# Order of TensorE's products in steps 1 to 3 of a block: the RNN's products moved from behind the input projection to ahead of it

**Profile.** How to read it: one execution, slowest core, us unless ns; L and a number is a source line. 1 busy time by engine, 2 the same in 40 slices (tenths; PEclk the granted TensorE clock), 3 DMA queues, 4 the chain that set the end, 5 groups by cost and what they waited for, 6 DMA issues and landing times.

```text
span 1766.7 us, 61636 instructions
## 1 busy us (share of the span) xinstructions
PE 1720.7 (97%) x28304; PEld 1622.7 (92%) x28304; DVE 1219.2 (69%) x2695; ACT 750.8 (42%) x1632; POOL 18.9 (1%) x43
## 2 busy tenths in 40 slices
PE   5899999999999999999999999999999999999997
PEld 4899999999999999999999999999999999999996
DVE  8876666666666666666666666666676666666667
ACT  4544444444434444444444344444434444444443
POOL 1000000000000000000000000000000000000000
PEclk9999999999999999999999999999999999999999
DMA  7000000000000000000000000000000000000000
GB/s 277 2 14 26 26 26 7 21 26 26 26 16 12 26 26 26 26 14 14 26 26 26 26 3 26 26 26 26 14 15 26 26 26 26 8 20 26 14 14 26
DMA packets 15044, 48.13 MB, mean 27 GB/s; under 512 B 1344, under 2 KB 1472, under 8 KB 14784
## 3 DMA queue, kind: packets, MB, share of 16 engines
q1 hardware_dynamic: 14640, 44.06, 6.9%
q10 hardware_dynamic: 144, 0.13, 0.0%
HBM read 27.40 MB, written 16.78 MB: 25 GB/s over the span
## 4 chain that ended last, share of the span: by engine, by line
PE 74%; DVE 16%; ACT 7%; issue 2%; DMA 0%; POOL 0%; ACTq 0%; DVEq 0%; POOLq 0%
PE ps_proj L793 39%; PE ps_ig L804 7%; PE ps_fo L804 7%; PE ps_ig L805 4%; PE ps_fo L805 4%; PE ps_rnn L804 3%; DVE x_lo L575 2%; PE ps_ig L808 2%; PE ps_fo L808 2%; PE ps_rnn L805 2%; DVE z_ig L583 2%; DVE z_fo L583 1%; DVE z_lo_ig L580 1%; DVE z_lo_fo L580 1%; PE ps_fo L807 1%
## 5 line engine op out<-in xcount | busy, mean ns | idle before, releaser
L793 PE MATMUL ps_proj<-x_hi,wx_hi 128*128 128x256 f16 x2016 | 550.9, 273 | 26.4 <-DVE wx_lo L539 20.7
L793 PE MATMUL ps_proj<-x_hi,wx_lo 128*128 128x256 f16 x2016 | 550.7, 273 | 0.0
L793 PE MATMUL ps_proj<-x_lo,wx_hi 128*128 128x256 f16 x2016 | 550.7, 273 | 0.0
L804 PE MATMUL ps_ig<-h_parts,wh_hi 128*128 128x128 f16 x3072 | 355.9, 220 | 6.0 <-DVE wh_lo L539 3.9
L804 PE MATMUL ps_fo<-h_parts,wh_hi 128*128 128x128 f16 x3072 | 354.5, 220 | 0.0
L805 PE MATMUL ps_ig<-h_parts,wh_lo 128*128 128x64 f16 x3072 | 352.3, 193 | 0.0
L805 PE MATMUL ps_fo<-h_parts,wh_lo 128*128 128x64 f16 x3072 | 351.1, 193 | 0.0
L804 PEld LDWEIGHTS ps_ig<-h_parts,wh_hi 128*128 128x128 f16 x3072 | 288.2, 98 | 7.3 <-issue 4.1
L804 PEld LDWEIGHTS ps_fo<-h_parts,wh_hi 128*128 128x128 f16 x3072 | 287.6, 98 | 0.2 <-DVE wh_lo L539 0.2
L805 PEld LDWEIGHTS ps_ig<-h_parts,wh_lo 128*128 128x128 f16 x3072 | 274.3, 98 | 0.0
L805 PEld LDWEIGHTS ps_fo<-h_parts,wh_lo 128*128 128x128 f16 x3072 | 273.6, 98 | 0.0
(11 more groups left out here) (115 smaller groups left out, 3436.6 us busy)
## 6 DMA issues: line engine op xcount, KB each, us to landing
xT<-in_x SPq DMA_DIRECT2D x32, 512.0 KB, 3.5
out<-arena SPq DMA_DIRECT2D x32, 512.0 KB, 2.6
arena<-in_Wx SPq DMA_DIRECT2D x5, 1024.0 KB, 9.0
arena<-in_Wh SPq DMA_DIRECT2D x5, 1024.0 KB, 13.9
h0T<-in_h ACTq DMA_DIRECT2D x1, 128.0 KB, 4.6
bias<-in_biases SPq DMA_DIRECT2D x1, 10.0 KB, 11.7
```

What stands on the lines that cost most here:

```text
L793: last = nc.tensor.matmul(result, weights[w][:, k, columns:columns + P], moving(v, k), start=(n == 0), stop=(n == len(terms) - 1))
L804: nc.tensor.matmul(whole, hi, both, start=(k == 0), stop=False)
```

**Old kernel.**

| what | value |
|---|---|
| time, median of 3 runs | 1768.53 us (1768.51 to 1769.22) |
| time of the profiled execution | 1768.45 us |
| span of the profile | 1766.7 us |
| TensorE matmul busy | 1720.7 us, 97% |
| VectorE busy | 1219.2 us, 69% |
| ScalarE busy | 750.8 us, 42% |
| mean granted TensorE clock | 0.998 |
| chain that ended last, by engine | PE 74%, DVE 16%, ACT 7%, issue 2% |

**Task.**

```python
def lstm(x, h0, Wx, Wh, b):                      # D = H = 512, four gates
    xz = jnp.einsum('ntd,dk->ntk', x, Wx) + b
    def step(carry, xz_t):
        prev_h, prev_c = carry
        ai, af, ao, ag = jnp.split(xz_t + prev_h @ Wh, 4, axis=1)
        next_c = sigmoid(af) * prev_c + sigmoid(ai) * tanh(ag)
        next_h = sigmoid(ao) * tanh(next_c)
        return (next_h, next_c), next_h
    ...
def rnn(x, h0, Wx, Wh, b):
    xw = jnp.einsum('ntd,dh->nth', x, Wx) + b
    def step(h_prev, xw_t):
        h_next = jnp.tanh(xw_t + h_prev @ Wh)
        return h_next, h_next
    ...
x = x + lstm(x, cond_1024, L0_cond_Wx, L0_cond_Wh, L0_cond_b)   # x: (64, 128, 512)
x = x + rnn(x, cond_1024, L1_cond_Wx, L1_cond_Wh, L1_cond_b)
```

**Modification.** In steps 1, 2 and 3 of every block that has an RNN part and a next block's projection (blocks 1 to 30), the RNN's products are issued straight behind the gates, ahead of the five or six projection chunks. In step 0 and in the last block the order stays. The semaphores that are waited for, the arithmetic and the other engines' programs are the same.

```diff
                         last_products(s - 1)
+                    if s > 0 and k.rnn and k.next_x:
+                        rnn_products(k.late_rnn_step(s))
                     if (s > 0 or k.first) and k.next_x:
                         if s == (0 if k.first else 1):
 
@@
                                 pe.wait_ge(proj_read, m - len(prologue_banks) + 1)
                             input_products(bank(k, m), wx0, GATE_COLUMNS[m],
                                            lambda v, c: x_parts[v][:, c, :]).then_inc(proj_done, 1)
-                    if k.rnn:
+                    if k.rnn and (s == 0 or not k.next_x):
                         rnn_products(k.late_rnn_step(s), first=k.rnn_first and s == 0)
```

**Estimate beforehand.** TensorE was taken to bound the steady blocks, so order changes only its waits. From 1768.5 us, adding 25 for the boundary waits and taking off 10.5 for step 1 gave 1783 us, range 1777 to 1790.

**Effect.** Slower: a run takes 0.93% more time than it did.

The changed kernel takes 1785.17 us (median of 4 runs, 1784.55 to 1785.41) against 1768.52 us before: 16.65 us more, a ratio of 1.0093 with a 95% interval of 1.0075 to 1.011.

The account below looks back on a forecast made before the run.

Parts of the forecast that it names:

- the wait in step 1: In step 1's projection, the fourth chunk's wait for the second's copy would go: 30 times 0.35 us, 10.5 us saved.
- The hidden state and the RNN's state: Before the next gates: hidden state at most 1.36 us later, at no cost; RNN's state ready when the gates end.
- the wait at the boundary: At a block's end, step 0's gates wait for the last projection chunk's copy: 30 times 0.83 us, 25 us added.
- its two readings: Boundary wait's size: some 0.8 us from the copy's end, or 0.86 us from one such wait already in the trace.

**Why the prediction was right.**

**The main cause.** The change takes away the work that hid a copy at the end of each block of four time steps. There TensorE finishes the input projection for the next block, whose last chunk ScalarE must copy out of PSUM, and the gates (the LSTM's recurrent products) of the next block wait for that copy; 1.36 us of RNN products used to stand between, and now nothing does. In the changed kernel's trace the first matmul of the gates starts 1.02 us after the start of the projection's last instead of 0.11, at 30 boundaries: 27.3 us. With the move made only in the last of the four time steps (step 3), the one that ends at the boundary, the kernel lost 27.1 us (1795.41 against 1768.28 us). With the full move kept and that one wait put behind the first half of the gates, it took 1757.52 us: the loss was gone, and the kernel before gained nothing from the same edit (1768.28 us with it and without).

**The gain set against it.** The prediction said that the wait in step 1 (the second of the four), of the fourth projection chunk for the second one's copy, would go, for 30 times 0.35 us, 10.5 us. With the move made in step 1 alone the kernel gained 11.0 us (1757.30 us), and that wait stands nowhere in its trace. The breaks that went held 10.6 us in the trace of before; the other 0.4 us of the gain are not explained.

**The hidden state and the RNN's state.** The prediction said that both would come later and still in time. TensorE's waits for the hidden state were 1.4 us before and 1.0 after, all in the first block, those for the RNN's state 6.1 and 6.1, all in the last; the blocks that the change touches have none. The kernel with all three steps reordered and the gates' wait moved has the same 1.4 and 6.1 us and ran 10.8 us faster than before.

**The size.** Predicted 1783 us, measured 1785.17. The term that was a little small is the wait at the boundary: put at 0.83 us, it measured 0.91. With the terms as the traces have them the sum is 1768.5 + 27.3 - 10.6 = 1785.2 us. The prediction's 0.83 lies between its two readings. One, 0.80, was a copy that ends at 901.92 and gates that start 0.04 us later; in the changed kernel the gates start 0.14 us after the copy's end on record (910.42 + 0.56 = 910.98 to 911.12). The other, 0.86, was the one such wait that the trace of before already held, at the end of the first block: 0.7 us idle plus the overlap that a break in the stream loses, 0.27 - 0.11 = 0.16 us. In the timeline of before that idle time reads 0.75 us, and the sum is 0.91:

```profile
95.33 0.56 ACT L362 ACTIVATE arena<-ps_proj,bias,unscale_x 128x256 f32<-128x256 f32 x1 [0.64 <-PE ps_proj L793]
...
96.04 0.22 PE L804 MATMUL ps_ig<-h_parts,wh_hi 128*128 128x128 f16 x1 [0.75 <-ACT arena L362]
```

The reading of the same wait in the same trace was the right one, up to its rounding.

**Why a change that looks like a tie lost.** TensorE does the same work in both orders; in step 1 the new order helps, and for step 2 the runs leave no cost that they resolve. What decides is which of two products stands last before the gates' wait, which asks for the projection to be done and copied: the RNN's products were the filler there, since that wait doesn't ask for them. Nor do the gates' products need the copy themselves: they read the hidden state and weights alone (`ps_ig<-h_parts,wh_hi`). VectorE's sums behind them read the copied chunks, and for the first eight chunks of the gates those are not the ones copied last, which is why the wait could be put later.

**What to carry to other kernels.**

Before moving a piece of work on the engine that sets the time, ask what runs under it: where a wait just behind it costs nothing, the piece may be what hides it, and the price of moving it is the way from the last matmul over the copy to the next one, counted once for each place (here 0.31 us to the copy's start, 0.56 of copy and 0.14 to the next matmul, less the 0.11 that matmuls are apart anyway). Read that price from a place where the same wait already stands bare, from the start of one matmul to the start of the next, and not from the idle time alone: each break here cost 0.16 us more than the 0.19 or 0.75 us of idle time on record (0.35 and 0.91 us). If only a part of what follows needs the awaited data, or what is made from it does, put the wait ahead of that part: here the first eight of 16 chunks of gates could go first, and the same order that lost 16.65 us then gained 10.8.

**What the runs showed of the hardware that had not been expected.**

The time from the copy's end on record to TensorE's next matmul was not the same in the two waits for a copy: 0.06 us inside the projection (923.68 + 0.54 = 924.22 to 924.28) and 0.14 us at the gates (910.98 to 911.12). Each holds at every such place of its trace within 0.01 us, whichever of the two tiles (`arena`, `xz_even`) the copy writes, so the tile is not the reason; what is was not tried. In neither wait was the weight load done ahead, though nothing else occupied TensorE: it starts at 924.28 with its matmul, and at 911.09, 0.03 us before it.
